# Turned pixels of a criss-cross attention kernel, loaded two lines at a time

## The edit

Two neighbouring lines are loaded by one transfer of 384 KB into two neighbouring slots, with one semaphore for the pair. It waits until both slots have been mixed, and the mixes of both lines wait for the pair. In the column half the two lines lie side by side in `x_pix`, 4 KB for a partition; in the row half they are two runs of 2 KB. In the loop over the column units the pair takes the place of the odd line's load.

```diff
@@ -149,6 +149,14 @@
         def turned_fills(line):
             return sum(turned_slot(n) == turned_slot(line) for n in range(line + 1))
 
+        def pair_of(line):
+            return turned_slot(line) // 2
+
+        def x_turned_pair(line):
+
+            slot = turned_slot(line)
+            return x_turned[:, slot:slot + 2, :] if slot < KEPT else x_turned_more[:, slot - KEPT:slot - KEPT + 2, :]
+
         def x_turned_of(line):
             slot = turned_slot(line)
             return x_turned[:, slot, :] if slot < KEPT else x_turned_more[:, slot - KEPT, :]
@@ -164,7 +172,7 @@
         wv_in = [sem("wv_in%d" % k) for k in range(KT)]
         x_arrived = [sem("x_arrived%d" % s) for s in range(SLOTS + TAIL)]
         x_early_in = [None] + [[sem("x_early_in%d_%d" % (t, k)) for k in range(KT)] for t in range(1, EARLY + 1)]
-        turned_in = [sem("turned_in%d" % n) for n in range(TURNED)]
+        turned_in = [sem("turned_in%d" % n) for n in range(TURNED // 2)]
         rest_in = [sem("rest_in0"), sem("rest_in1")]
         out_stored = sem("out_stored")
 
@@ -235,12 +243,13 @@
                 sp.dma_start(x_early[t][:, k, :], x_col_blocks[:, k, t * UP:(t + 1) * UP])\
                   .then_inc(x_early_in[t][k], 16)
 
-            def load_turned(line):
-
-                if turned_line_before(line) is not None:
-                    sp.wait_ge(mix_done, turned_line_before(line) + 1)
-                pixels = x_pix[:, line, :] if line < W else x_pix[line - W, :, :]
-                sp.dma_start(x_turned_of(line), pixels).then_inc(turned_in[turned_slot(line)], 16)
+            def load_turned_pair(line):
+
+                if turned_line_before(line + 1) is not None:
+                    sp.wait_ge(mix_done, turned_line_before(line + 1) + 1)
+                pixels = (x_pix[:, line:line + 2, :] if line < W else
+                          x_pix[line - W:line - W + 2, :, :].rearrange("h w c -> w h c"))
+                sp.dma_start(x_turned_pair(line), pixels).then_inc(turned_in[pair_of(line)], 16)
 
             def load_wv(k):
 
@@ -263,29 +272,31 @@
             load_early_x(1, KT - 1)
             for k in range(KT):
                 load_early_x(2, k)
-            for n in range(LINES):
+            for n in range(0, LINES, 2):
                 load_early_x(3, n)
-                load_turned(n)
-            for n in range(LINES, TURNED):
-                load_turned(n)
+                load_turned_pair(n)
+                load_early_x(3, n + 1)
+            for n in range(LINES, TURNED, 2):
+                load_turned_pair(n)
             for t in range(EARLY + 1, AHEAD):
                 for k in range(KT):
                     load_x(t, k)
             for t in range(COLS):
                 for j in range(LINES):
-                    load_turned(t * LINES + j + TURNED)
+                    if j % 2 == 1:
+                        load_turned_pair(t * LINES + j - 1 + TURNED)
                     if t + AHEAD < COLS - 2:
                         load_x(t + AHEAD, j)
                     elif COLS - 2 <= t + AHEAD - 1 < COLS:
                         load_x(t + AHEAD - 1, j)
                     if t == COLS - 4:
                         load_wv(j)
-            for line in range(COLS * LINES + TURNED, (COLS + 2) * LINES):
-                load_turned(line)
+            for line in range(COLS * LINES + TURNED, (COLS + 2) * LINES, 2):
+                load_turned_pair(line)
             for g in range(ROWS):
                 if COLS + g + 2 < UNITS:
-                    for j in range(LINES):
-                        load_turned((COLS + g + 2) * LINES + j)
+                    for j in range(0, LINES, 2):
+                        load_turned_pair((COLS + g + 2) * LINES + j)
                 if g == 0:
                     load_rest(0)
                 for m in range(KT):
@@ -343,7 +354,7 @@
                 line = u * LINES + j
                 if j == 0:
                     pe.wait_ge(turn_done, u + 1)
-                pe.wait_ge(turned_in[turned_slot(line)], turned_fills(line) * 16)
+                pe.wait_ge(turned_in[pair_of(line)], turned_fills(line) * 16)
                 if line_before(line) is not None:
                     pe.wait_ge(*y_taken(line_before(line)))
                 for k in range(KT):
```

## The computation

```python
q = jnp.einsum('bchw,oc->bohw', x, wq) + bq[None, :, None, None]
k = jnp.einsum('bchw,oc->bohw', x, wk) + bk[None, :, None, None]
v = jnp.einsum('bchw,oc->bohw', x, wv) + bv[None, :, None, None]
att_h = softmax(jnp.einsum('bchw,bcgw->bwhg', q, k), axis=-1)
out_h = jnp.einsum('bcgw,bwhg->bchw', v, att_h)
att_w = softmax(jnp.einsum('bchw,bchg->bhwg', q, k), axis=-1)
out_w = jnp.einsum('bchg,bhwg->bchw', v, att_w)
return gamma[0] * (out_h + out_w) + x
```

## The kernel as it stood

| | value |
|---|---|
| median of 3 runs | 477.36 us |
| profiled execution, its own time | 478.44 us |
| its span, slowest core | 476.6 us |
| spans of the 8 cores | 464.8 to 476.6 us |
| TensorE matmul busy | 450.3 us (94%) |
| VectorE busy | 360.5 us (76%) |
| ScalarE busy | 235.2 us (49%) |
| GpSimd busy | 195.3 us (41%) |
| moved by DMA | 96.51 MB, 202 GB/s over the span |
| single turned lines loaded | 192, of 192 KB each |

### Profiler output for the unedited kernel

One profiled execution on the slowest core, in us unless ns is written; L12 is line 12 of the kernel. 1 busy time (PEld: TensorE's weight loads), 2 busy tenths in 40 slices (PEclk: granted clock), 3 DMA queues, 4 the chain that ended last, 5 costly groups with the idle time before them and its releaser, 6 DMA issues.

```text
span 476.6 us, 12648 instructions; the slowest of 8 cores (464.8 to 476.6 us)
## 1 busy us (share of the span) xinstructions
PE 450.3 (94%) x4896; PEld 424.1 (89%) x4896; DVE 360.5 (76%) x851; ACT 235.2 (49%) x701; POOL 195.3 (41%) x197
## 2 busy tenths in 40 slices
PE   4797999999999887899999999999999999999997
PEld 3676988899898676799999999999999999999996
DVE  3657988899899868577777777777777777777742
ACT  3645777677776664244444444444444444444210
POOL 0633666666666255323333333333333333333330
PEclk9858999999999979999999999999999999999999
DMA  7984899999999663556666666666666666666645
GB/s 175 270 211 131 208 252 254 255 258 262 260 230 254 177 162 95 168 166 197 197 197 197 199 198 199 200 199 200 199 199 199 200 199 200 200 199 200 199 133 198
DMA packets 62683, 96.51 MB, mean 202 GB/s; under 512 B 6304, under 2 KB 43680, under 8 KB 62624
## 3 DMA queue, kind: packets, MB, share of 16 engines
q1 hardware_dynamic: 62624, 95.71, 72.5%
HBM read 76.81 MB, written 18.87 MB: 201 GB/s over the span
## 4 chain that ended last, share of the span: by engine, by line
PE 76%; DMA 13%; DVE 2%; issue 2%; ACT 2%; SPq 2%; POOL 2%; POOLq 0%; DVEq 0%; ACTq 0%
PE v_ps L368 40%; PE y_ps L351 18%; DMA x_turned<-x_pix 6%; PE score_bank L339 5%; PE v_ps L351 4%; DMA x_turned_more<-x_pix 3%; DMA y<-x_grp 3%; PE v_ps L311 2%; PE y_ps L311 2%; PE v_ps L339 2%; DMA small<-gamma 1%; PE y_ps L317 1%; PE v_ps L317 1%; DVE probs_turned_even L568 1%; SPq L230 1%
## 5 line engine op out<-in xcount | busy, mean ns | idle before, releaser
L662 POOL TENSOR_TENSOR y_lo<-y,y_hi 128x384 fp32r<-128x384 f32 x96 | 96.8, 1010 | 187.4 <-ACT y_hi L479 185.4
L368 PE MATMUL v_ps<-y_hi,wv_hi 128*128 128x384 f32 x384 | 131.4, 342 | 4.3 <-DVE y L593 2.3
L368 PE MATMUL v_ps<-y_lo,wv_hi 128*128 128x384 f32 x384 | 129.2, 336 | 0.4 <-POOL y_lo L662 0.4
L368 PE MATMUL v_ps<-y_hi,wv_lo 128*128 128x384 f32 x384 | 128.9, 336 | 0.0
L568 DVE STREAM_TRANSPOSE probs_turned_even<-probs 32x128 f32<-32x128 f32 x324 | 97.5, 301 | 6.4
L479 ACT CAST y_hi<-y 128x384 fp32r<-128x384 f32 x96 | 49.0, 514 | 103.1 <-PE v_ps L368 85.6
L351 PE MATMUL y_ps<-probs_turned_even,x_turned 96*64 96x96 f32 x1792 | 83.0, 250 | 1.2 <-DVE probs_turned_even L568 0.8
L586 DVE TENSOR_TENSOR y<-y_ps,y 128x384 f32<-128x384 f32 x96 | 76.5, 870 | 8.1 <-PE y_ps L351 8.0
L351 PEld LDWEIGHTS y_ps<-probs_turned_even,x_turned 96*64 96x64 f32 x1792 | 76.4, 139 | 6.0 <-issue 3.0
L466 ACT ACTIVATE score_bank<-score_bank,small 96x96 f32<-96x96 f32 x144 | 43.2, 300 | 75.3 <-DVE small L549 75.2
L368 PEld LDWEIGHTS v_ps<-y_hi,wv_hi 128*128 128x128 f32 x384 | 72.2, 188 | 7.6 <-DVE y L593 2.6
(11 more groups left out here) (64 smaller groups left out, 576.8 us busy)
## 6 DMA issues: line engine op xcount, KB each, us to landing
x_turned<-x_pix SPq DMA_DIRECT2D x160, 192.0 KB, 5.0
y<-x_grp SPq DMA_DIRECT2D x24, 768.0 KB, 5.6
out<-y SPq DMA_DIRECT2D x46, 384.0 KB, 2.6
arrivals<-x_cols SPq DMA_DIRECT2D x47, 192.0 KB, 6.6
x_turned_more<-x_pix SPq DMA_DIRECT2D x32, 192.0 KB, 6.4
qk<-x_cols SPq DMA_DIRECT2D x28, 192.0 KB, 6.8
y<-x_cols SPq DMA_DIRECT2D x12, 192.0 KB, 7.3
qk_line<-x_cols SPq DMA_DIRECT2D x9, 192.0 KB, 7.0
```

The lines of the kernel that those rows point to most:

```text
L368: mm = pe.matmul(v_ps[m][:, 0:UP], w[:, k, m * P:(m + 1) * P], ys[:, k, :], start=(k == 0 and n == 0), stop=(k == KT - 1 and n == TERMS - 1))
L662: pool.tensor_tensor(y_lo[:, k, :], y[:, k, group(g)], y_hi[:, k, :].bitcast(F32), ALU.subtract)\
```

## Timing with the edit

Change in run time: +1.9%.

The changed kernel takes 487.93 us (median of four runs: three at 486.41 to 488.59, and one at 529.14, in which the cores of one die had a mean granted clock of 0.81 to 0.87; ratios and means over cores here leave such runs out). The kernel before, run beside it, takes 477.72 us. The ratio is 1.0188, with a 95% interval of 1.0136 to 1.0240: slower by about 9 us. The forecast was 475.0 us, in a range of 470.5 to 482.0.

A forecast was written before the change was run, and what follows sets the result against it. The prediction took TensorE and the transfers to be both at their limit in the column half, and TensorE always busy in the row half. It summed 477.4 - 2.8 + 0.4 = 475.0 us, range 470.5 to 482.0.

The forecast's parts named there:

- Only the column half can move: Row half: TensorE busy all the time at DMA share 0.65, so no change; column half: TensorE and transfers both at their limit.
- Fewer and longer packets shorten the full queue: Column half: half the turned loads, contiguous runs of 4 instead of 2 KB; a fixed packet cost would shorten the saturated queue.
- the forecast's gain of 2.8 us: TensorE's waits for turned pixels, 5.6 us in all, were estimated to fall by about half, 2.8 us.
- The deadline for a pair: Column half: both lines must have landed for the third mix instead of the fourth, one mix, 0.88 us, less time.
- 0.4 us in all: What the later first pair and the earlier deadline were together estimated to give back of the gain.
- the queue drains: Column half: a waiting TensorE stops asking for loads, so latency falls; deadline costs little if the rate is not worse.
- The rival: Column half: transfer rate unchanged, earlier deadline costs 0.4 us in some 20 units, 8 us, giving 485.4 us; slower: chance 0.33.

## Looking back

### Why the prediction was wrong

The changed kernel took 487.93 us against 477.72 us, and the main cause is the waits that come with a pair, in a column half whose transfers leave no slack. There are three rules. An emptied slot stays empty until its neighbour has been mixed as well (late issue). The load of the even line stands behind one more load (place). Neither line of a pair can be mixed before both have landed (joint landing). With only these rules and still two single transfers for a pair, the kernel was as slow as the changed one (ratio 1.0183 against 1.0188); with the place alone it was as fast as the kernel before (1.0001), so the coupled waits are what costs. With half of each load of pixels for q and k left out, the same pairs cost nothing in the column half (the first value matmul started at 175.4 us with single lines and with pairs).

| what the kernel has of the change | ratio (95% interval) | TensorE idle, 60 to 150 us, mean of 8 cores |
|---|---|---|
| nothing | 1 | 2.95 us |
| place in the order of issue | 1.0001 (0.9963 to 1.0038) | 4.22 us |
| joint landing | 1.0034 (1.0001 to 1.0066) | 3.74 us |
| late issue | 1.0044 (1.0000 to 1.0088) | 4.42 us |
| late issue and place | 1.0134 (1.0089 to 1.0178) | 4.84 us |
| all three, two transfers for a pair | 1.0183 (1.0135 to 1.0231) | 6.16 us |
| all, one transfer in runs of 2 KB | 1.0191 (1.0130 to 1.0253) | 7.71 us |
| the change itself | 1.0188 (1.0136 to 1.0240) | 7.79 us |

Whether the parts simply add is not settled. By the ratios of the slowest core 0.44% + 0.34% + 0.01% is 0.8%, against 1.8% together, but each has an interval of 0.3% or more to either side. By idle time they do add: 1.47 + 0.79 + 1.27 = 3.5 us over the kernel before, against 3.2 us for all three with two transfers. By the mean span of the 8 cores they nearly do: 0.69% + 0.42% + 0.17% = 1.3%, against 1.5%. What can be said is that late issue with its place is the larger part (1.34% of 1.83%), and that the joint landing adds the rest.

Now the steps, one by one.

- *Only the column half can move.* Right in the main. From 210 to 330 us, in the row half, TensorE was busy 120.00 of 120 us before and after, and 7.8 of the 9.4 us that the mean span grew are there before the first value matmul. The other 1.6 us were not isolated.
- *Fewer and longer packets shorten the full queue, and half of TensorE's 5.6 us of waits for turned pixels go.* Wrong, and the forecast's gain of 2.8 us with it. The packet records of the slowest core, 60 to 150 us, give a mean of 132 ns for a packet of 2048 bytes before and 273 ns for one of 4096 bytes after, twice as much and a little more. (Core 0 before, core 5 after; the number is the sum of the durations of the packets of that size over their count.) A pair cost the same with one transfer in runs of 2 KB (1.0191) as with two (1.0183). The Trainium skill, in "DMA: Bandwidth & Descriptors", section "Bandwidth", "Why small descriptors are slow", puts a fixed cost of about 3 cycles on a packet and calls concatenation worth it only at 256 B or less. The trace agrees that nothing is won from 2 to 4 KB. The Trainium skill, in "DMA: Bandwidth & Descriptors", section "Bandwidth", "Measured", advises batching to 1 MiB or more for 75% of the peak, from transfers of a single core issued by GpSimd. In this kernel going from 192 to 384 KB gained nothing; the DMA engines were already busy throughout (DMA share 1.03).
- *The deadline for a pair is one mix, 0.88 us, earlier.* Right, for each line: the odd one loses the mix at the landing, the even one at the issue. In the chain of waits a turn, from one awaited landing to the next, is two units long and went from 12.07 and 12.13 us to 13.38 us, of which 0.66 us is the second mix behind the landing and most of the rest a longer landing. The forecast put 0.4 us in all, of the whole run, on this and on a later start.
- *A TensorE that waits asks for fewer loads, so the queue drains, landing gets quicker and the deadline costs little.* This is the step that failed and turned the sign. Fewer loads were asked for: from 60 to 150 us, mean of the 8 cores, SyncE stood waiting for mixes 51 us instead of 37, and the rate went from 250 to 235 GB/s. But the DMA share stayed at 1.03, and loads of pixels for q and k, of 192 KB in both kernels, landed in 7.6 us instead of 6.3 (medians of the slowest core, 96 to 151 us). So a pair, with an estimated 6.0 us from its issue to the mix that wants it, took 7.1 to 7.3 us to land, and TensorE's waits for turned pixels grew from 2.6 to 7.7 us in that stretch, where 0.4 us had been allowed for. That it takes the other traffic to make the pairs costly is shown: with half of each load of pixels for q and k left out, single lines took 472.78 us and pairs 473.95 us, and a pair landed in 4.9 us.
- *The rival: the rate stays, and the deadline costs half a mix, 0.4 us, in some 20 units, so 485.4 us.* This is near what happened, 2.5 us short of the 487.93 us. The size per unit was about right: from 60 to 150 us, some 15 units, the waits grew by 5.1 us, 0.34 us in each (an estimate, with 6 us for a unit). Its premise was not: the rate fell. And the deadline at the landing alone cost only 0.3%; it takes the late issue too. The rival had a chance of 0.33.

What stays open is why the transfers took longer. That the rate fell is no riddle: a unit moves the same bytes, and TensorE got 5.6% less done in the stretch (82.2 us busy against 87.0), while the rate fell by 6%. But the share stayed, as each packet took longer. Packets of 1536 bytes, which the change leaves alone, took 100 ns before and 110 ns after (60 to 150 us, all 8 cores). They took 100 and 101 ns in the two kernels that kept the order of issue and had only one of the coupled waits, about 105 ns in the three with the order of the pair and single transfers, and 108 ns with one transfer in runs of 2 KB. So the order of issue goes with about half of the lengthening, yet alone it cost no time, though a line landed in 7.4 us instead of 6.4 with it (mean over the cores of their medians). Why the order does this was not isolated.

### What to carry to other kernels

Before loading buffers in pairs, write out one turn of a slot: mixed, freed, issued, landed, mixed again. A pair takes one user's time from each of its two buffers, from the first before the issue and from the second after the landing. Set what is left against the landing time under the load that the kernel has: here an estimated 6.0 us against 7.1 to 7.3 us with full transfers, which cost 1.9%, and against 4.9 us with less traffic, which cost nothing in the column half. Larger transfers earned nothing here, where the DMA engines were busy throughout, and a full queue did not drain because its consumer waited.

### What the runs showed of the hardware

Doubling a run from 2048 to 4096 bytes doubled the time of its packet, 132 to 273 ns, and gave no rate. Transfers showed a DMA share of 1.03 at a mean of 250 GB/s and at 235 GB/s alike, so the share does not tell how much a full set of queues moves. A change of nothing but the order in which the same loads were issued took packets of 1536 bytes from 100 to 105 ns, with no change in the kernel's time. And the same 384 KB took 7.3 us to land at a share of 1.03 and 4.9 us at 0.76, so at least 2.4 of the 7.3 us were other traffic.
